# The last mixer's tree: reordered opening, VectorE's additions for its last two levels, and other counts of dummy matmuls

**Profiler page.** The page is one execution under the profiler, slowest core; times in us unless marked ns, Lnnn a source line. Parts: engine busy times, 40 slices in busy tenths (PEclk is TensorE's granted clock), DMA queues, the critical chain, the costliest instruction groups (busy, mean ns, idle before and its releaser), DMA issues.

```text
span 316.8 us, 7824 instructions; the slowest of 8 cores (314.9 to 316.8 us)
## 1 busy us (share of the span) xinstructions
PE 275.8 (87%) x3199; PEld 187.6 (59%) x3199; DVE 179.3 (57%) x526; ACT 151.2 (48%) x276; POOL 29.3 (9%) x57
## 2 busy tenths in 40 slices
PE   3799999989798978999989899988897899898893
PEld 2456874655465647998555456644556687684351
DVE  4365887155567363212564554745666695963673
ACT  6436664557342455454424644453547682521361
POOL 5002551000000007000000010000021000010210
PEclk9999999999999999999999999999999899999999
DMA  8999999500000000000000000000000000000000
GB/s 186 306 325 348 327 340 347 199 0 2 2 0 2 2 0 4 1 0 2 0 2 2 0 0 3 2 2 3 0 0 4 2 3 2 2 4 2 2 0 18
DMA packets 2307, 19.38 MB, mean 61 GB/s; under 512 B 224, under 2 KB 864, under 8 KB 1376
## 3 DMA queue, kind: packets, MB, share of 16 engines
q1 hardware_dynamic: 2272, 18.89, 18.3%
HBM read 18.76 MB, written 0.13 MB: 60 GB/s over the span
## 4 chain that ended last, share of the span: by engine, by line
PE 66%; DVE 20%; ACT 6%; issue 5%; DMA 1%; DVEq 1%; SPq 0%; ACTq 0%
PE PS L322 8%; PE PS L1797 6%; PE PS L1818 5%; PE PS L1326 3%; PE PS L1245 3%; PE PS L1209 2%; PE PS L1336 2%; PE PS L2186 2%; PE PS L934 2%; PE PS L935 2%; PE PS L1302 2%; DVE turned L1440 2%; PE PS L941 1%; PE PS L2174 1%; DMA masks<-in_masks 1%
## 5 line engine op out<-in xcount | busy, mean ns | idle before, releaser
L322 PE MATMUL PS<-masks 128*128 128x512 bf16 x189 | 50.9, 385 | 7.8 <-DVE ss L2521 1.1
L182 ACT ACT_TABLE_LOAD x32 | 41.1, 1283 | 1.3 <-PEq L2929 0.7
L322 PEld LDWEIGHTS PS<-masks 128*128 128x128 bf16 x189 | 16.1, 99 | 31.8 <-DVE mv L390 6.1
L1426 ACT ACTIVATE big<-PS 128x1536 f32<-128x1536 f32 (+2 forms) x15 | 17.6, 1194 | 21.4 <-PE PS L1326 21.4
L1245 PE MATMUL PS<-masks 128*128 128x256 bf16 (+1 forms) x104 | 19.6, 287 | 2.4 <-DVE qk L1444 1.5
L1844 ACT ACTIVATE big<-PS,w_l_attend 128x256 f32<-128x256 f32 x32 | 13.6, 477 | 10.5 <-PE PS L1818 10.5
L1440 DVE TENSOR_REDUCE turned<-PS 128x4 f32<-128x512 f32 (+1 forms) x16 | 14.6, 953 | 6.9 <-PE PS L1302 6.9
L1818 PE MATMUL PS<-UT,w_l_up 128*128 128x256 f32 x64 | 15.4, 384 | 0.9 <-ACT big L1844 0.9
L1245 PEld LDWEIGHTS PS<-masks 128*128 128x128 bf16 x104 | 9.2, 97 | 10.8 <-issue 3.8
L1797 PEld LDWEIGHTS PS<-w_l_down,big 128*128 128x128 f32 x128 | 15.3, 192 | 0.3
L1797 PE MATMUL PS<-w_l_down,big 128*128 128x128 f32 x128 | 15.4, 275 | 0.0
(11 more groups left out here) (411 smaller groups left out, 559.5 us busy)
## 6 DMA issues: line engine op xcount, KB each, us to landing
w_l_up<-in_l_up SPq DMA_DIRECT2D x2, 2048.0 KB, 32.8
w_l_down<-in_l_down SPq DMA_DIRECT2D x2, 2048.0 KB, 38.8
w_l<-in_l SPq DMA_DIRECT2D x1, 3041.5 KB, 53.7
w_l_experts<-in_l_experts SPq DMA_DIRECT2D x1, 3038.0 KB, 14.7
w_l_attend<-in_l_attend SPq DMA_DIRECT2D x1, 1724.0 KB, 21.6
w_l_mixer<-in_l_mixer SPq DMA_DIRECT2D x1, 913.0 KB, 46.3
w_l_mixer<-in_l_mixer SPq DMA_DIRECT2D x1, 689.0 KB, 16.0
masks<-in_masks SPq DMA_DIRECT2D x1, 272.0 KB, 4.1
```

What stands on the lines that cost most here:

```text
L182: act.preload_act_table(func)
L322: pe.matmul(self.PS[:, bank, :], self.ident_bf[:], self.masks[:, 0:512].bitcast(BF16), start=True, stop=True)
L1426: act.activation(ex[g % 2][:, :, c0:c1], PS[:, base:base + 4, c0:c1], ACT.Exp, scale=scale).then_inc(exp_ready, 1)
```

**Old kernel.**

| what | value |
| --- | --- |
| time, median of 3 | 319.21 us (318.92 to 319.29) |
| profiled execution: its own time, span of its slowest core (core 7) | 318.59 us, 316.8 us |
| spans of the 8 cores | 314.9 to 316.8 us |
| mean granted TensorE clock of the cores, as a share of full speed | 0.994 to 0.999 |
| busy on core 7: PE, DVE, ACT, POOL | 275.8, 179.3, 151.2, 29.3 us |
| chain that ended last, by engine | PE 66%, DVE 20%, ACT 6%, issue 5% |
| dummy matmuls on core 7 (L322) | 189, 50.9 us busy, 8% of the chain |

**Reference program.**

```python
q = silu(x @ Wq); k = silu(x @ Wk); v = x @ Wv        # 256 tokens, 8 heads, 16 channels
log_f = log_sigmoid(x @ Wf1 @ Wf2); s = 1 - exp(log_f)  # 8 heads, 64 slots
def step1(hk, t):                                     # a state of 16 x 64 for each head
    hk = hk * exp(g_t)[:, :, None, :] + k_t[..., :, None] * s_t[..., None, :]
    return hk, einsum('bhk,bhkm->bhm', q_t, hk)
ok = scan(step1)                                      # the scores of the slots
qv = softmax(ok)
ov = scan(step2, qv, s, v, g)                         # the same scan back to channels
out = rms(ov * sigmoid(x @ Wg1 @ Wg2)) * norm_w @ Wo
```

**Patch.** In the opening of the tree, ScalarE makes its first two copies ahead of the q-k products of the high levels; VectorE's first multiplication of the suffix goes ahead of the high mask, and this mask is done in two halves, of which TensorE waits for the first before it turns level 0. TensorE's `cross(0)` goes ahead of both `spread_rows`, and a dummy matmul stands ahead of the products of the last level. At the end of the tree, `cross(7)` goes ahead of `add(5)`; the additions of levels 6 and 7 are no longer matmuls but two VectorE additions into `start`. In `l3back` the dummies of the last three levels are gone. The two attention functions, which run five times in the whole kernel, end with three dummies where they ended with one.

```diff
--- before.py
+++ after.py
@@ -71,7 +71,7 @@
 WARM_CHOOSE, WARM_PAIRS, WARM_SUMS, WARM_LEVEL = 6, 8, 3, 1
 WARM_WIDE, WARM_FINISH, WARM_SOFT, WARM_BACK = 3, 4, 3, 2
 WARM_RAW, WARM_PREPARE = 2, 2
-WARM_PROJECT, WARM_ATTEND, WARM_OUT, WARM_GATE, WARM_SHARED = 3, 2, 1, 10, 2
+WARM_PROJECT, WARM_ATTEND, WARM_OUT, WARM_END, WARM_GATE, WARM_SHARED = 3, 2, 1, 3, 10, 2
 
 
 class Chain:
@@ -1407,7 +1407,7 @@
                 for t in range(NT):
                     project(t)
             net.ends["pe"] = (projected, NT)
-            net.keep_warm(pe, WARM_OUT)
+            net.keep_warm(pe, WARM_END)
 
         def take_out(engine, g):
             engine.wait_ge(out_ready, g + 1)
@@ -2012,7 +2012,7 @@
 
     w, PS, big = net.w, net.PS, net.big
     M, DK, HP, H, HALF = 64, 16, 4, 8, 512
-    LEVELS, MASKED_LEVELS, LAST = 8, 6, 7
+    LEVELS, MASKED_LEVELS, LAST, ADDED = 8, 6, 7, 6
     FULL = HP * TOK
 
     def flat(ap):
@@ -2040,7 +2040,7 @@
         net.room, [HALF, HALF, FULL, HALF, HALF, HALF, HALF, HALF, LEVELS * P])
     nil, start = kept[1][:, 0:TOK].bitcast(BF16), soft_slots
     narrow_rows = net.RT[:]
-    scaled_soft = [scaled0, scaled1]
+    scaled_soft, last_weighted = [scaled0, scaled1], scaled1
     q_rows, k_rows, qk_rows = (a.rearrange("p (g t) -> p g t", g=2) for a in (q_flat, k_flat, qk_flat))
     v_by_level = v_flat.rearrange("p (l c) -> p l c", l=LEVELS)
     soft, soft_s = (flat(big[:, 4 * i:4 * i + 2, :]) for i in range(2))
@@ -2179,11 +2179,7 @@
                 pe.wait_ge(weighed, l + 1)
                 for i in range(2):
                     bank, src = PS[:, 6 + i, :], weighted[l % 2][:, i * TOK:(i + 1) * TOK]
-                    if l == LAST:
-                        ins = pe.matmul(bank.rearrange("p (s c) -> p s c", s=2)[:, :, P:TOK], w["ident"][:], src.rearrange("p (s c) -> p s c", s=2),
-                                        start=False, stop=True, skip_group_check=True)
-                    else:
-                        ins = pe.matmul(odd(bank, l), w["ident"][:], packed(src, l), start=False, stop=False, skip_group_check=True)
+                    ins = pe.matmul(odd(bank, l), w["ident"][:], packed(src, l), start=False, stop=l == ADDED - 1, skip_group_check=True)
                 ins.then_inc(added, 1)
 
             pe.wait_ge(k_copied, 4)
@@ -2194,6 +2190,7 @@
             pe.wait_ge(gate_ready, 1)
             pairs(range(4, LAST), 4).then_inc(high_ready, 1)
             pe.wait_ge(low_masked, 1)
+            net.keep_warm(pe, WARM_LEVEL, bank=0)
             for g in range(2):
                 for j in range(4):
                     rows = slice(32 * j, 32 * j + 32)
@@ -2208,30 +2205,33 @@
                 return ins
 
             turn(0)
+            pe.wait_ge(last_taken, 1)
+            cross(0)
+            pe.wait_ge(high_masked, 2)
             pe.wait_ge(multiplied, 1)
             spread_rows(0)
-            pe.wait_ge(last_taken, 1)
-            cross(0)
             turn(1)
             spread_rows(1).then_inc(spread, 1)
-            for l in range(1, LEVELS):
-                if l + 1 < LEVELS:
-                    turn(l + 1)
+            for l in range(1, LAST):
+                turn(l + 1)
                 cross(l)
                 if l == 1:
                     pe.wait_ge(cleared, 1)
                     pe.wait_ge(started, 1)
                     for t in range(NT):
                         pe.matmul(PS[:, 6 + t, :], net.ident_bf[:], nil, start=True, stop=False, skip_group_check=True)
+                elif l == LAST - 1:
+                    cross(LAST)
                 add(l - 1)
-            add(LAST)
 
         @block.scalar
         def _(act):
-            def save(l):
+            def save_q(l):
                 if l:
                     act.wait_ge(q_mul, l)
                 act.activation(packed(sources[l], l), even(suffix if l else source_all, l), ACT.Identity).then_inc(q_saved, 1)
+
+            def save_p(l):
                 if l:
                     act.wait_ge(p_mul, l)
                 act.activation(packed(prefixes[l], l), odd(prefix, l), ACT.Identity).then_inc(p_saved, 1)
@@ -2244,44 +2244,56 @@
 
             act.wait_ge(decay_ready, 2)
             act.wait_ge(s_ready, 1)
+            save_q(0)
+            save_p(0)
             act.wait_ge(high_ready, 1)
             act.activation(high_pairs[:, :, :, 2, :], PS[:, 4:8, 0:384].rearrange("p j (g l c) -> p j g l c", g=2, l=3)[:, :, :, 2, :],
                            ACT.Identity).then_inc(high_taken, 1)
-            save(0)
             act.wait_ge(last_ready, 1)
             act.activation(last_pairs, PS[:, 0:4, 0:TOK].rearrange("p j (g c) -> p j g c", g=2), ACT.Identity).then_inc(last_taken, 1)
             for l in range(LEVELS):
                 take_turned(l)
                 if l + 1 < LAST:
-                    save(l + 1)
+                    save_q(l + 1)
+                    save_p(l + 1)
             load_table(net, act, ACT.Exp)
 
         @block.vector
         def _(dve):
             masks = w["tree_masks"]
 
-            def grow(l):
+            def factors(l):
                 r = 1 << l
                 p_even, p_odd, q_even = even(prefix, l), odd(prefix, l), even(suffix, l)
-                if l == 0:
-                    dve.wait_ge(suffixed, 1)
                 ends, starts = p_even[:, :, r - 1:r], p_odd[:, :, r - 1:r]
                 if l == LAST - 1:
                     p_odd, ends, q_even, starts = p_odd[:, 1::2], ends[:, 1::2], q_even[:, 0::2], starts[:, 0::2]
-                shape = list(p_odd.shape)
+                return p_odd, ends, q_even, starts
+
+            def grow_q(l):
+                _, _, q_even, starts = factors(l)
+                if l == 0:
+                    dve.wait_ge(suffixed, 1)
                 dve.wait_ge(q_saved, l + 1)
-                dve.tensor_tensor(q_even, q_even, bc(starts, shape), ALU.mult).then_inc(q_mul, 1)
+                dve.tensor_tensor(q_even, q_even, bc(starts, list(q_even.shape)), ALU.mult).then_inc(q_mul, 1)
+
+            def grow_p(l):
+                p_odd, ends, _, _ = factors(l)
                 dve.wait_ge(p_saved, l + 1)
                 dve.wait_ge(q_mul, l + 1)
-                dve.tensor_tensor(p_odd, p_odd, bc(ends, shape), ALU.mult).then_inc(p_mul, 1)
+                dve.tensor_tensor(p_odd, p_odd, bc(ends, list(p_odd.shape)), ALU.mult).then_inc(p_mul, 1)
                 dve.wait_ge(p_mul, l + 1)
+
+            def grow(l):
+                grow_q(l)
+                grow_p(l)
 
             def weigh(l):
                 dve.wait_ge(crossed, l + 1)
-                if l >= 2:
+                if 2 <= l < LAST:
                     dve.wait_ge(added, l - 1)
                 if l == LAST:
-                    dve.tensor_tensor(weighted[l % 2].rearrange("p (s c) -> p s c", s=HP), PS[:, 2 * (l % 2), :].rearrange("p (s c) -> p s c", s=HP),
+                    dve.tensor_tensor(last_weighted.rearrange("p (s c) -> p s c", s=HP), PS[:, 2 * (l % 2), :].rearrange("p (s c) -> p s c", s=HP),
                                       of_tile(prefix, 1), ALU.mult).then_inc(weighed, 1)
                 else:
                     dve.wait_ge(p_saved, l + 1)
@@ -2292,20 +2304,29 @@
             dve.wait_ge(low_ready, 1)
             dve.tensor_tensor(low_pairs.rearrange("p j g l c -> p j g (l c)"), PS[:, 0:4, :].rearrange("p j (g c) -> p j g c", g=2),
                               bc(masks[:, 0:4 * M].unsqueeze(1).unsqueeze(1), [P, 4, 2, 4 * M]), ALU.mult).then_inc(low_masked, 1)
+            grow_q(0)
             dve.wait_ge(high_ready, 1)
             dve.wait_ge(high_taken, 1)
-            dve.tensor_tensor(high_pairs.rearrange("p j g l c -> p j g (l c)")[:, :, :, 0:2 * M],
-                              PS[:, 4:8, 0:384].rearrange("p j (g c) -> p j g c", g=2)[:, :, :, 0:2 * M],
-                              bc(masks[:, 4 * M:6 * M].unsqueeze(1).unsqueeze(1), [P, 4, 2, 2 * M]), ALU.mult).then_inc(high_masked, 1)
-            grow(0)
+            for j in (0, 2):
+                dve.tensor_tensor(high_pairs[:, j:j + 2].rearrange("p j g l c -> p j g (l c)")[:, :, :, 0:2 * M],
+                                  PS[:, 4 + j:6 + j, 0:384].rearrange("p j (g c) -> p j g c", g=2)[:, :, :, 0:2 * M],
+                                  bc(masks[:, 4 * M:6 * M].unsqueeze(1).unsqueeze(1), [P, 2, 2, 2 * M]), ALU.mult).then_inc(high_masked, 1)
+            grow_p(0)
             weigh(0)
             grow(1)
             dve.wait_ge(spread, 1)
             dve.tensor_tensor(start, flat(PS[:, 6:8, :]), source_all, ALU.mult).then_inc(started, 1)
-            for l in range(1, LEVELS):
+            for l in range(1, ADDED):
                 if l + 1 < LAST:
                     grow(l + 1)
                 weigh(l)
+            weigh(LAST - 1)
+            dve.wait_ge(weighed, LAST)
+            dve.tensor_tensor(odd(start, LAST - 1), odd(start, LAST - 1), packed(weighted[(LAST - 1) % 2], LAST - 1), ALU.add).then_inc(started, 1)
```

(10 more changed lines are left out.)

**Predicted.** TensorE was taken to bound the tree's steady part, a handing on between engines its ends. 1.05 + 0.5 + 0.6 - 0.3 = 1.85 us, with 0.1 us for the clock, led to 317.3 us, range 316.2 to 318.5.

**Effect.** Change in run time: -0.43%.

| | kernel before | changed kernel |
| --- | --- | --- |
| undisturbed executions | 318.92 to 319.63 us | 317.81, 317.93, 317.94, 318.19 us |
| ratio to before, 95% interval | | 0.9957 (0.9945 to 0.9970), so 1.4 us less (1.0 to 1.8) |
| span of the slowest core in the profile | 316.8 us | 316.4 us |

A forecast was written before the change was run, and what follows sets the result against it.

The forecast's parts named there:

- end of the tree: End of the tree: VectorE runs five operations of about 0.70 us in a row, so the turns start 1.05 us earlier.
- attention ends: Ends of the attentions: two more dummies mostly fill idle time, but lose 0.2 us at one site, 0.1 us at another.
- opening: Opening of the tree: half a mask and the spread off the way to the first cross gain an estimated 0.5 us.
- second scan: Second scan: three dummies go, two on the chain, each delaying TensorE's next work about 0.32 us; 0.6 us gained.
- clock: Opening on core 7: granted clock 0.50 lost about 1 us; less idling and one more dummy may avoid it, 0.1 us.

**Why the prediction was right in its time, and where its steps missed.**

The change made the kernel 1.4 us faster (ratio 0.9957, 95% interval 0.9945 to 0.9970; 319.25 us before, 317.8 to 318.2 after). 317.3 us was forecast, within 316.2 to 318.5. The time fell inside the range. The end of the tree came as forecast and the attention ends cost nearly what was forecast; the opening, the second scan and the clock did not come as forecast.

**The main cause is the end of the tree.** In it TensorE's last cross (its multiplication of the scaled sources with the q-k products) goes ahead of an addition, and the last two additions move to VectorE. The stretch from level 6's cross to the first turn of the softmax stage fell from 5.49 to 4.36 us on every core, and it did the same, 1.13 us, when this part alone was put into the kernel before. The forecast was 1.05 us, from five VectorE operations in a row, and in a row they were: this step was right. In the new timeline VectorE no longer waits, and TensorE waits 0.58 us for it instead.

**The opening of the tree was forecast at 0.5 us and gave nothing.** Opening and levels take 20.35 us instead of 20.28, and 20.28 to 20.33 us when the new opening alone is put into the kernel before. (The rest of the 0.07 us goes with the attention ends: with these undone it was 20.30.) The step that failed is the end of that sum: I took what the first cross gains for what the stage gains. On core 1, counted from VectorE's mask of the low levels, the first cross starts at 5.11 us instead of 5.63, as forecast, and VectorE weighs level 0 at 6.00 instead of 6.45, but it must then wait 0.28 us for the spread, which was only moved behind the cross and not away, so that `start` begins at 8.37 instead of 8.57; the banks are cleared at 9.82 instead of 9.94; and ahead of the prefix product of level 2 VectorE pauses 0.47 us, on all eight cores, where the same place had 0.11 us before, so that TensorE's turn of level 4 comes at 13.40 instead of 13.35. The 0.45 us are used up in three steps. Timeline of VectorE, core 1 of the changed kernel:

```profile
246.46 0.69 DVE L2302 TENSOR_TENSOR w_l_experts<-PS,w_l_up 128x512 f32<-128x512 f32 x1 [1.28 <-issue]
...
248.83 1.23 DVE L2318 TENSOR_TENSOR w_l_experts<-PS,w_l_down 128x1024 f32<-128x1024 f32 x1 [0.28 <-PE PS L2203]
249.97 0.68 DVE L2278 TENSOR_TENSOR w_l_up<-w_l_up 128x512 f32<-128x512 f32 x1
251.12 0.69 DVE L2284 TENSOR_TENSOR w_l_up<-w_l_up 128x512 f32<-128x512 f32 x1 [0.47 <-DVE w_l_up L2278]
```

The same places in the kernel before, core 1, where the low mask starts at 240.94:

```profile
246.57 0.69 PE L2174 MATMUL PS<-big,turned 64*64 64x64 f32 x32
...
247.39 0.69 DVE L2290 TENSOR_TENSOR w_l_experts<-PS,w_l_up 128x512 f32<-128x512 f32 x1 [0.94 <-PE PS L2174]
...
249.51 1.23 DVE L2304 TENSOR_TENSOR w_l_experts<-PS,w_l_down 128x1024 f32<-128x1024 f32 x1
...
250.65 0.68 DVE L2273 TENSOR_TENSOR w_l_up<-w_l_up 128x512 f32<-128x512 f32 x1
...
251.44 0.69 DVE L2276 TENSOR_TENSOR w_l_up<-w_l_up 128x512 f32<-128x512 f32 x1
```

In the changed kernel the trace names the product ahead of the pause (L2278) as what ended it, but that had ended at 250.65, and the other operation that it waits for, ScalarE's copy of the level, at 249.53; why the pause is there is open. It stood on every undisturbed core of every kernel with the new opening and on none with the old one.

**The second scan was forecast at 0.6 us and gave 0.24.** That two of the three dummies stand on the chain was right; that each costs 0.32 us was not. A dummy delayed the small matmuls behind it by 0.23 us, and their weight loads ran under it. Without it the work behind these matmuls follows 0.54 us after their start instead of 0.43, so each dummy on the chain gives 0.23 - 0.11 = 0.12 us: 13.78 to 13.54 us, and 13.53 when only the three dummies are taken out of the kernel before. In the changed kernel five of the eight cores kept less than that (13.60 to 13.91 us). The Trainium skill, "TensorE: Matmul & The Clock Gate", in the section "Step-by-step: what each phase is for", says that the next weights can be loaded while a matmul runs; the trace agrees, with a load that starts at 280.96 us under a dummy of 280.95.

**The attention ends were forecast to cost 0.3 us and cost 0.21** (0.14 us behind the first, 0.07 behind the fifth, where 0.2 was forecast, nothing at the others), and some 0.05 in the tree. But the size was only half of what they do. In the profiles of all kernels, with one dummy there, 9 cores of 38 fell to half clock behind the second or fourth attention and lost 1.65 us; with three, none of 34. The prediction priced them at full clock alone: the profile of before had no such core behind an attention.

**The clock was looked for in the right place, but the gain forecast there did not come, and its price was too low.** I held that the new opening may spare the one core that ran it at a granted clock of 0.50 and put the loss at about 1 us; it is 1.6 us. In the changed kernel two cores of eight ran it so, one of them the slowest (316.4 us; the others 313.7 to 315.0). Such a loss is more than all the other steps together save, and the metric is the slowest core. The kernel before has ten undisturbed executions whose cores are on record: in nine the slowest core had a mean clock of 0.990 or less, and in the tenth, the profiled one, it was the core that ran the opening at 0.50. In the changed kernel the slowest core had 0.993 or less in all four. So both times hold such a loss, and their difference is left to the stages. Four undisturbed executions of the changed kernel with the opening of before had no such core and took 316.4 to 316.8 us; one with the new opening and the attention ends of before had none either and took 316.3 us. At full clock the two openings take the same (20.34 to 20.43 us with the levels, against 20.33 to 20.51), so what parts these times is the fall of a core and not the opening's work. Whether the new opening makes falls more frequent is open. Over all executions, disturbed dies left out, 9 of 78 cores of the changed kernel had a mean clock of 0.993 or less, and 4 of 84 with the old opening in it; run side by side, 3 of 36 and 1 of 40.

So the stages sum to -1.09 us on a core at full clock, where -1.85 was forecast, and the interval of the measured 1.4 us (1.0 to 1.8) holds that sum. That the time lies in the range is in part luck: the opening and the second scan were sized too large, and whether the slowest core falls moves the time by 1.4 us more, which the prediction did not know. The range was wide enough for both.

**What to carry to other kernels.**

Follow a gain to the end of its stage: a piece of work that is moved behind the first consumer still has to come before the next one, and what is won at the first cross is lost again there. Before taking a dummy matmul out, look which weight loads start under it. And look at all cores of several profiles, since a fall of the clock that each core has one time in four (9 of 38 here) is met by some core of eight in nearly every execution. Where the metric is the slowest core, compare the mean clock of that core before comparing two times: here 316.3 to 316.8 us without a fall and 317.2 us or more with one were the same kernels but for small edits. An end of a chain where one engine waits for another and then does all the rest is the place to move an addition over: it gave 1.13 us where 1.05 was counted.

**What the runs showed of the hardware that I had not expected.**

TensorE's clock falls at the same few places of the program and at random among the cores. Ahead of 300 us the undisturbed cores showed a granted clock below 0.97 (in windows of 4 us) only in three places: near 85 us (behind the second attention), near 180 us (behind the fourth) and near 246 us (in the opening of the tree), each time to the lower level (0.50, which is 1.2 of 2.4 GHz), at a price of 1.60 to 1.66 us (once, without the dummy in the opening, 1.7 us or more). Behind the second attention two cores with the same 0.79 or 0.80 us of idle TensorE went different ways, fifteen dummies taking 5.10 us on one and 3.44 us on the other; with three dummies ahead, which leave 0.36 us idle, all 34 cores stayed at full clock there. The Trainium skill, "TensorE: Matmul & The Clock Gate", in the section "HAM oscillation — how this bites in real kernels", describes a loop whose idle time throws the clock back in every pass. Here, in these runs, the same idle time threw it back on some cores and not on others. Apart from these stretches, most stages of different cores and chips agreed to a few hundredths of a microsecond (the end of the tree was 4.35 or 4.36 us on every undisturbed core of the five kernels that have the new end), so that a stage read in the traces settled what the times could not.
